# A GNN layer: three source tiles of 32 in each lap copied from SBUF by VectorE and ScalarE, where there were two, with address lists loaded in two parts

**Profile.** The page is one execution under the profiler, slowest core; times in us unless marked ns, Lnnn a source line. Parts: engine busy times, 40 slices in busy tenths (PEclk is TensorE's granted clock), DMA queues, the critical chain, the costliest instruction groups (busy, mean ns, idle before and its releaser), DMA issues.

```text
span 1934.8 us, 59734 instructions
## 1 busy us (share of the span) xinstructions
PE 1404.6 (73%) x10272; PEld 1254.7 (65%) x10272; DVE 1421.4 (73%) x7986; ACT 1143.4 (59%) x7077; POOL 1413.2 (73%) x1480
## 2 busy tenths in 40 slices
PE   5777776777777777777767677777677677768776
PEld 5766666666766667676656566666666666657665
DVE  3497777777777677767777787878778778778784
ACT  2376655566566566555655565656656656656662
POOL 1677777777777777777777777777777777777773
PEclk8798878787788787777788988888878879888887
DMA  8833323333232333233332233323323333333331
GB/s 204 253 94 88 84 78 83 83 80 83 78 85 81 81 83 82 77 83 83 82 80 77 77 83 82 83 78 83 84 80 84 82 79 83 84 81 82 84 82 45
DMA packets 172303, 170.99 MB, mean 88 GB/s; under 512 B 71163, under 2 KB 135092, under 8 KB 171844
## 3 DMA queue, kind: packets, MB, share of 16 engines
q0 software_dynamic: 46944, 96.24, 19.0%
q1 hardware_dynamic: 111300, 64.35, 12.1%
q10 hardware_dynamic: 13698, 7.28, 1.8%
HBM read 151.34 MB, written 16.36 MB: 87 GB/s over the span
## 4 chain that ended last, share of the span: by engine, by line
POOL 63%; issue 22%; DMA 7%; DVE 3%; PE 2%; DVEq 1%; POOLq 1%; SPq 0%; ACT 0%; ACTq 0%
POOL ag L298 63%; DMA ag<-src_table,slot_idx 4%; DMA src_table<-ag 2%; DVE hid L400 1%; DVEq L271 1%; DVE own_x L276 1%; DMA dst_table<-hid 1%; DMA xc<-x_t 1%; POOLq L230 0%; PE bank L461 0%; PE bank L336 0%; POOLq L295 0%; PE bank L353 0%; DMA dst_table<-picks 0%; DMA own_columns<-resid 0%
## 5 line engine op out<-in xcount | busy, mean ns | idle before, releaser
L298 POOL DMA_INDIRECT ag<-src_table,slot_idx x1467 | 1406.7, 959 | 497.0 <-issue 435.3
L276 DVE COPY own_x<-xc 64x4 uint8 x6144 | 675.6, 196 | 139.1 <-issue 134.5
L286 ACT ACTIVATE own_x<-xc 64x4 uint8 x6144 | 638.5, 190 | 202.5 <-issue 200.4
L336 PE MATMUL bank<-picked,picks 128*128 128x128 f32 x3128 | 556.9, 330 | 36.4 <-ACT picks L368 27.4
L353 PE MATMUL bank<-oh,hid 128*128 128x96 f32 x3128 | 512.3, 317 | 58.8 <-ACT hid L378 57.6
L353 PEld LDWEIGHTS bank<-oh,hid 128*128 128x128 f32 x3128 | 471.0, 231 | 89.1 <-ACT hid L378 66.2
L336 PEld LDWEIGHTS bank<-picked,picks 128*128 128x128 f32 x3128 | 480.1, 233 | 58.3 <-ACT picks L368 26.3
L378 ACT ACTIVATE hid<-hid 128x512 f32<-128x512 f32 x343 | 215.4, 628 | 396.6 <-DVE hid L400 395.6
L322 PE MATMUL bank<-ident_bf,oh 128*96 128x128 bf16 x1564 | 187.4, 252 | 344.3 <-DVE oh L386 343.8
L322 PEld LDWEIGHTS bank<-ident_bf,oh 128*96 128x96 bf16 x1564 | 134.8, 144 | 413.5 <-DVE oh L386 389.7
L400 DVE TENSOR_TENSOR hid<-bank,ag 128x512 f32<-128x512 f32 (+1 forms) x391 | 257.2, 658 | 186.9 <-DMA ag<-src_table,slot_idx 163.3
(11 more groups left out here) (62 smaller groups left out, 389.3 us busy)
## 6 DMA issues: line engine op xcount, KB each, us to landing
picks<-edge_t SPq DMA_DIRECT2D x391, 64.0 KB
ag<-src_table,slot_idx POOLq DMA_INDIRECT x1467
picked<-dst_table SPq DMA_DIRECT2D x391, 48.0 KB
src_table<-ag SPq DMA_DIRECT2D x25, 256.0 KB, 4.9
dst_table<-picks SPq DMA_DIRECT2D x17, 256.0 KB, 4.5
xc<-x_t ACTq DMA_DIRECT2D x8, 400.0 KB, 15.7
resid<-x_rows SPq DMA_DIRECT2D x24, 128.0 KB
out<-resid ACTq DMA_DIRECT2D x24, 128.0 KB
```

Source lines behind the costliest of these rows:

```text
L276: done = copy(own_x[:, 1 - par, c:c + 1].bitcast(u8), xc[0:D, :].bitcast(u8)[:, ds(offset, 4)])
L286: return nc.scalar.activation(to, of, ACT.Copy)
L298: pool.indirect_dma_start(out=ag[:, k, j * DH:(j + 1) * DH], out_offset=None, in_=src_table, in_offset=bass.IndirectOffsetOnAxis(ap=slot_i ...
L336: last = nc.tensor.matmul(ps_h[q][:, j * DH:(j + 1) * DH], picks[:, r, j * P:(j + 1) * P], picked[:, r, :], start=True, stop=j < own)
```

**Old kernel.**

| | before |
|---|---|
| time, median of 3 runs | 1938.56 us (1938.1 to 1983.2) |
| the profiled execution's own time | 1936.61 us |
| its span in the profile | 1934.8 us |
| mean granted TensorE clock | 0.828 of full speed |
| PE / PEld busy | 1404.6 us (73%) / 1254.7 us (65%) |
| DVE (VectorE) busy | 1421.4 us (73%) |
| ACT (ScalarE) busy | 1143.4 us (59%) |
| POOL (GpSimd) busy | 1413.2 us (73%) |
| gathers (indirect DMAs on GpSimd) | 1467 |
| column copies on VectorE / ScalarE | 6144 / 6144 |

**Task.**

```python
# x (12500, 64), src and dst (200000,), dst sorted, edge_attr_32 (200000, 32)
msg_in = jnp.concatenate([nodes[row], nodes[col], edge_features], axis=-1)   # row = src, col = dst
messages = relu(msg_in @ mW1 + mb1) @ mW2 + mb2
aggregated = jax.ops.segment_sum(messages, col, num_segments=nodes.shape[0])
upd_in = jnp.concatenate([nodes, aggregated], axis=-1)
x = _layernorm(x + relu(upd_in @ uW1 + ub1) @ uW2 + ub2, axis=-1)
```

**Modification.** In each lap three tiles instead of two aren't gathered: the last tile of groups 1, 3 and 5, in place of the last two tiles of group 4. So 384 columns a lap are copied instead of 256, 48 in each group instead of 32; VectorE copies 20 of them (16 before) and ScalarE 28 (16 before). The list in HBM holds the column's address in SBUF (`4 * node + x_at`) instead of its offset (`4 * node`), so that the address arithmetic of each copy is gone from the code. Each engine loads its part of the list into registers by two instructions instead of one: 12 addresses ahead of the wait of the relu (ScalarE) or of the addition (VectorE), and the rest, 16 or 8, behind it; all copies follow behind both. The relu is split in two in three groups of a lap instead of one.

```diff
@@ -37,12 +37,13 @@
 UPD_LAP = ITERS - CHUNKS + TAIL
 TB = 4
 TSTEPS = -(-BLOCKS // TB)
-OWN_K = 4
-OWN_TILES = 2
-OWN_AT = (TPG - OWN_TILES) * DH
+OWN_OF = (0, 1, 0, 1, 0, 1, 0, 0)
+OWN_TILES = sum(OWN_OF)
 OWN = OWN_TILES * P
 OWN_N = OWN // UNROLL
-OWN_DVE = 16
+OWN_DVE = 20
+DVE_AHEAD = 12
+ACT_AHEAD = 12
 XPARTS = 8
 XP = NODES // XPARTS
 ASLOTS = UNROLL
@@ -107,6 +108,7 @@
         agg_t = sb("agg_t", [DH, NODES])
         xc = sb("xc", [P, NODES])
         resid = sb("resid", [P, BLOCKS * D])
+        x_at = nc.lookup_mloc(xc).addr
 
 
         src_idx = sb("src_idx", [P, TILES + TPG], i32)
@@ -139,7 +141,7 @@
 
         dst_g = resid[0:GROWS, 0:GPP * GE].bitcast(i32)
         dst_g_real = resid[0:GROWS, GPP * GE:2 * GPP * GE]
-        own_i = resid[0:ITERS + 1, 3 * GPP * GE:3 * GPP * GE + OWN].bitcast(i32)
+        own_i = resid[0:ITERS + 1, 3 * GPP * GE - OWN:3 * GPP * GE].bitcast(i32)
         base_all = resid[:, 2 * GPP * GE:2 * GPP * GE + GROUPS]
 
         a_out = [ag[:, n, :] for n in range(ASLOTS)]
@@ -240,11 +242,11 @@
 
         def gathered_tiles(k):
 
-            return TPG - OWN_TILES * (k == OWN_K)
+            return TPG - OWN_OF[k]
 
         def has_own(k, lap):
 
-            return k == OWN_K and not (isinstance(lap, int) and lap == 0)
+            return OWN_OF[k] > 0 and not (isinstance(lap, int) and lap == 0)
 
         def fetch_own_list(sp, lap, par):
 
@@ -252,7 +254,7 @@
 
         def load_own(sp, k, lap, par):
 
-            if k == OWN_K + 1 and not (isinstance(lap, int) and lap == ITERS - 1):
+            if k == 5 and not (isinstance(lap, int) and lap == ITERS - 1):
                 if not (isinstance(lap, int) and lap == 0):
                     sp.wait_ge(s_own_dve, lap * UNROLL)
                     sp.wait_ge(s_own_act, lap * UNROLL)
@@ -263,28 +265,33 @@
             if k == 0:
                 eng.wait_ge(s_own_list, (lap + 1) * 16)
 
-        def own_columns(eng, et, k, lap, par, a, b, copy, s_done):
-
-            if isinstance(lap, int) and lap == ITERS - 1:
-                return
+        def own_places(et, k, lap, par, a, b):
+
+            if a == b or isinstance(lap, int) and lap == ITERS - 1:
+                return []
             at = k * OWN_N
-            offsets = nc.values_load_multi_w_load_instructions(
-                own_list[0:1, par, at + a:at + b], engines=(et,), min_val=0, max_val=4 * (N_NODES - 1),
-                skip_runtime_bounds_check_because="four times the number of a node")[1]
-            for n, offset in enumerate(offsets):
-                c = at + a + n
-                done = copy(own_x[:, 1 - par, c:c + 1].bitcast(u8), xc[0:D, :].bitcast(u8)[:, ds(offset, 4)])
-            done.then_inc(s_done, 1)
-
-        def own_columns_dve(k, lap, par):
-
-            own_columns(nc.vector, ET.DVE, k, lap, par, 0, OWN_DVE, nc.vector.tensor_copy, s_own_dve)
-
-        def own_columns_act(k, lap, par):
+            return nc.values_load_multi_w_load_instructions(
+                own_list[0:1, par, at + a:at + b], engines=(et,), min_val=x_at, max_val=x_at + 4 * (N_NODES - 1),
+                skip_runtime_bounds_check_because="the address of a node's column in xc")[1]
+
+        def own_columns(k, lap, par, a, places, copy, s_done):
+
+            at = k * OWN_N + a
+            for n, place in enumerate(places):
+                done = copy(own_x[:, 1 - par, at + n:at + n + 1].bitcast(u8),
+                            xc[0:D, :].bitcast(u8)[:, ds(place - x_at, 4)])
+            if places:
+                done.then_inc(s_done, 1)
+
+        def own_columns_dve(k, lap, par, places):
+
+            own_columns(k, lap, par, 0, places, nc.vector.tensor_copy, s_own_dve)
+
+        def own_columns_act(k, lap, par, places):
 
             def copy(to, of):
                 return nc.scalar.activation(to, of, ACT.Copy)
-            own_columns(nc.scalar, ET.Activation, k, lap, par, OWN_DVE, OWN_N, copy, s_own_act)
+            own_columns(k, lap, par, OWN_DVE, places, copy, s_own_act)
 
         def gather(pool, g, k, lap, par, tiles=TPG):
 
@@ -331,7 +338,8 @@
             wait(pe, s_edge[r], n * 16)
             wait(pe, s_window[r], n * 16)
             wait(pe, s_pre, g - 1)
-            own = TPG - OWN_TILES if has_own(k, lap) else TPG
+            own = gathered_tiles(k) if has_own(k, lap) else TPG
+            before_k = sum(OWN_OF[:k])
             for j in range(TPG):
                 last = nc.tensor.matmul(ps_h[q][:, j * DH:(j + 1) * DH], picks[:, r, j * P:(j + 1) * P],
                                         picked[:, r, :], start=True, stop=j < own)
@@ -340,7 +348,7 @@
                         pe.wait_ge(s_own_dve, lap * UNROLL)
                         pe.wait_ge(s_own_act, lap * UNROLL)
                     last = nc.tensor.matmul(ps_h[q][:, j * DH:(j + 1) * DH],
-                                            own_x[:, par, (j - own) * P:(j - own + 1) * P],
+                                            own_x[:, par, (before_k + j - own) * P:(before_k + j - own + 1) * P],
                                             w_src[0:D, :], start=False, stop=True)
             last.then_inc(s_h, 1)
 
@@ -372,8 +380,9 @@
             q = k % 2
             wait(act, s_pre, g + 1)
             if has_own(k, lap):
-                act.activation(hid[:, q, OWN_AT:], ps_h[q][:, OWN_AT:], ACT.Relu)
-                act.activation(hid[:, q, 0:OWN_AT], hid[:, q, 0:OWN_AT], ACT.Relu).then_inc(s_relu, 1)
+                at = gathered_tiles(k) * DH
+                act.activation(hid[:, q, at:], ps_h[q][:, at:], ACT.Relu)
+                act.activation(hid[:, q, 0:at], hid[:, q, 0:at], ACT.Relu).then_inc(s_relu, 1)
                 return
             act.activation(hid[:, q, :], hid[:, q, :], ACT.Relu).then_inc(s_relu, 1)
 
@@ -396,7 +405,7 @@
             wait(dve, s_gathered[k], gathered_of(k, lap) - 16 * missing)
             wait(dve, s_h, g + 1)
             wait(dve, s_agg, g - 1)
-            w = OWN_AT if has_own(k, lap) else TPG * DH
+            w = (gathered_tiles(k) if has_own(k, lap) else TPG) * DH
             dve.tensor_tensor(hid[:, q, 0:w], ps_h[q][:, 0:w], ag[:, k, 0:w], ALU.add).then_inc(s_pre, 1)
 
         def next_indices(sp, k, lap, par):
@@ -1004,9 +1013,11 @@
                         own_listed(act, k, i)
                         if exists(g + 1):
                             copy_oh(g + 1, (k + 1) % UNROLL)
+                        places = own_places(ET.Activation, k, i, par, OWN_DVE, OWN_DVE + ACT_AHEAD)
                         if exists(g):
                             relu(g, k, i)
-                        own_columns_act(k, i, par)
+                        places += own_places(ET.Activation, k, i, par, OWN_DVE + ACT_AHEAD, OWN_N)
+                        own_columns_act(k, i, par, places)
                         if before(c) and k == 0:
                             act_square(c - 1)
                         elif before(c) and k == 2:
@@ -1053,7 +1064,7 @@
             dve.scalar_tensor_tensor(dst_g_real, dst_g, float(N_NODES), dst_g, ALU.is_lt, ALU.mult
                                      ).then_inc(s_base, 1)
             dve.wait_ge(s_own, 16)
-            dve.tensor_scalar(own_i, own_i, 4.0, None, ALU.mult).then_inc(s_own_4, 1)
+            dve.tensor_scalar(own_i, own_i, 4.0, float(x_at), ALU.mult, ALU.add).then_inc(s_own_4, 1)
             dve.wait_ge(s_base, 1)
             dve.tensor_scalar(base_f[:, :], base_mn[:, :], float(LAST_BASE), None, ALU.min
                               ).then_inc(s_win, 1)
@@ -1106,11 +1117,13 @@
                         own_listed(dve, k, i)
                         if exists(g + 2):
                             one_hot(g + 2, (k + 2) % UNROLL)
+                        places = own_places(ET.DVE, k, i, par, 0, DVE_AHEAD)
                         if exists(g):
                             add_source(g, k, i)
+                        places += own_places(ET.DVE, k, i, par, DVE_AHEAD, OWN_DVE)
                         if not (isinstance(g, int) and g < 2):
                             add_window(g - 2, (k - 2) % UNROLL, bases[k])
-                        own_columns_dve(k, i, par)
+                        own_columns_dve(k, i, par, places)
                         if before(c) and k == 1:
                             dve_variance(c - 1)
                         elif before(c) and k == 3:
@@ -1209,9 +1222,9 @@
         "x_t": np.ascontiguousarray(x_p.T),
         "src_first": np.ascontiguousarray(src_tiles[:, :UNROLL * TPG]),
         "src_all": src_tiles,
-        "src_own": np.concatenate([
-            src_p.reshape(ITERS, UNROLL, TPG, P)[:, OWN_K, TPG - OWN_TILES:, :].reshape(ITERS, OWN),
-            np.zeros((1, OWN), src_p.dtype)]),
+        "src_own": np.concatenate([np.concatenate(
+            [src_p.reshape(ITERS, UNROLL, TPG, P)[:, k, TPG - OWN_OF[k]:, :].reshape(ITERS, OWN_OF[k] * P)
+             for k in range(UNROLL)], axis=1), np.zeros((1, OWN), src_p.dtype)]),
```

**Effect.** The kernel now needs 1.2% less time.

| | before | after |
|---|---|---|
| time, median | 1939.19 us (8 runs) | 1915.15 us (8 runs, 1908.55 to 1922.86) |
| ratio, 95% interval | | 0.9878 (0.9858 to 0.9898) |
| profiled execution's own time, and its span | 1936.61, 1934.8 us | 1905.15, 1903.4 us |
| gathers, mean of one | 1467, 959 ns | 1419, 967 ns |
| last gather ends at | 1911.2 us | 1861.5 us |

What follows compares the result with a forecast made beforehand. GpSimd's gathers were taken as the bound: 48 gathers fewer at 1.26 us save 60 us, 1938.6 - 60 = 1878 us, plus 2 us for collisions. Predicted 1880 us, between 1868 and 1918.

Steps and rivals of the forecast that it cites:

- sign: Whole kernel: faster by over 2% given 0.76, within 2% 0.12, slower 0.12.
- One gather fewer a lap takes 60 us off GpSimd's path: GpSimd's gathers: one gather fewer in each of 48 laps, 1.26 us each with issue, saves 60 us.
- a group comes down to 4.57 us: Gather groups: the other engines keep to a group of 29/8 x 1.26 = 4.57 us.
- Without its register operation a copy takes 63 ns on ScalarE and 70 ns on VectorE: Column copies: without the 35 ns register operation, 63 ns instead of 98 on ScalarE, 70 instead of 110 on VectorE.
- 1.76 us for 28 copies: ScalarE's column copies: 28 take 1.76 us a group if the sequencer sets the pace; 16 took 1.57 us.
- The rival that was named, a pace set by the engine: ScalarE's copies stay at 98 ns, its group takes 5.05 us, the kernel about 2050 us; slower was given 0.12.
- ScalarE's group takes 3.9 us, 4.1 us with the update, under 4.57, so GpSimd stays the bound: ScalarE's group: 3.3 - 1.57 + 1.76 + 0.43 = 3.9 us, 4.1 us with node update, so GpSimd stays the bound.
- The update's 0.15 us: ScalarE's group: the node update adds 0.15 us, bringing 3.9 us to 4.1 us.
- The second load costs at most 0.43 us: ScalarE's second list load: at most 1.02 us, beside a one-hot copy of 0.59 us, so it adds at most 0.43 us.

**Why the prediction was right in its sign and wrong in its size.**

The time fell from 1939.2 to 1915.2 us, by 24 us; 59 us were forecast, from 48 gathers of 1.26 us fewer, with the other engines keeping up. The main cause of what was measured: the 48 gathers do go, and the last one ends 50 us earlier, but in the laps that also carry the node update the other engines no longer keep up with GpSimd: a group takes 4.789 us there and its gathers 4.627 us. 41.9 us of work are left behind the last gather instead of 23.6 us. The profiled executions account for 60 - 10 (slower gathers) - 18 (work left over) = 31 us. The other 7 us or so, between this and the 24 us of the medians, belong to executions that left no trace.

1. *One gather fewer a lap takes 60 us off GpSimd's path, if a group comes down to 4.57 us.* Right in kind. In the first half a group takes 4.590 us. Over the run the last gather ends 49.7 us earlier. The missing 10 us are slower gathers: the mean of one rose from 959 to 967 ns, 11.9 us over 1419 of them. With the list of addresses alone put into the kernel before, the mean rose to 980 ns and the kernel took 1967.5 us instead of 1941.6.

2. *Without its register operation a copy takes 63 ns on ScalarE and 70 ns on VectorE.* Right for VectorE, 74 ns where it was 110; wrong for ScalarE, 96 ns with the operation and without, so that this term of the sum, 1.76 us for 28 copies, measured 2.68 us. The rival that was named, a pace set by the engine, was true, but its price of 2050 us was not. It added 0.43 us a group for the second list load, and that did not come: the idle time of issue ahead of ScalarE's copies did not grow, it fell from 200 to 86 us over the whole run.

3. *ScalarE's group takes 3.9 us, 4.1 us with the update, under 4.57, so GpSimd stays the bound.* This is the step that failed. The sum was too small, through the 63 ns: from the relu at 1005.86 to the end of the next one-hot copy at 1010.18 a plain group measured 4.32 us, a slack of 0.25 us and not 0.67. And the conclusion doesn't follow from the sum: in the update laps ScalarE is busy or at issue for 4.32 us of a group as a mean, still under 4.57, and yet a group took 4.789. The update's 0.15 us (0.17 measured) was taken as a mean, on one engine alone, without the order in which the engines wait for each other. The update's relu stood behind 28 copies, TensorE waited 2.2 us for it once a lap, and the next group's products stood behind that.

4. *The lost time is a matter of slack and order in the update laps, shown three ways.* With the update's relu put ahead of the copies, and nothing left out, the kernel took 1890.8 us, and the tail behind the last gather was 23.5 us; the copies still took 96 ns each. With 12 of ScalarE's 28 copies left out it took 1886.5 us. With 12 of VectorE's 20 left out, and with them its second list load, 1883.0 us. As either engine's relief cures it, the cause is neither engine's total but the chain through ScalarE, TensorE and VectorE. How much each wait on this chain is worth by itself was not measured. That copies of 63 ns would have cured it too is likely, since they would have freed 0.92 us a group and the 12 left out freed 1.15 us (an estimate).

5. *The second load costs at most 0.43 us.* It cost less, but only because of the addresses: with the offsets put back and all else kept, the kernel took 2097.4 us, ScalarE being the chain. The forecast counted the register operations as time of the copies; their larger cost is that they keep ScalarE's sequencer from reaching the next load while copies still run (0.05 us ahead of the last copy's end instead of 0.96 us).

**What to carry to other kernels.**

Before a sequencer operation is priced as the pace of a stream of small instructions, look at the distance from one start to the next on that engine and ask if the engine alone would have it: here ScalarE's copies kept 96 ns and VectorE's went from 110 to 74 ns. What an unburdened sequencer brings may lie behind the stream, in loads that run beside it. A sum of one engine's work that stays under the bound does not show that the bound holds. When an engine's slack in a group shrinks to a few tenths of a microsecond, judge the laps with extra work by their own timeline, and put what other engines wait for ahead of the bulk work: that one move was worth 24 us, as much as the whole change.

**What the runs showed of the hardware.**

- A VectorE comparison with two operands in SBUF (the one-hot, 0.55 us) slows a GpSimd indirect DMA that it meets, by up to 0.6 us. Which gathers it slows depends on what VectorE did just before. In all eight traces a one-hot that starts 400 to 100 ns ahead of a gather's start slows it, by 22 to 330 ns. For one-hots that start 0 to 170 ns behind a gather's start: in the six traces without register operations the gather was slowed, by 414 to 592 ns, in 174 of the 177 cases in which VectorE went over to the one-hot at once from the instruction ahead of it, and in none of the 56 in which VectorE had been idle for 31 ns or more. In the two traces with a register operation ahead of each copy it was slowed in 2 of 75 and in none of 23. So a change that made VectorE's copies quicker made the two-tile kernel 1.3% slower (1967.5 against 1941.6 us), and putting the operations back in the three-tile kernel brought the time that its gathers of over 1 us take above the usual from 33 to 14 us.
- A list load's time grows with the registers: on VectorE 0.60 us for 8, 0.85 us for 12 and 1.10 us for 16, on ScalarE 0.78 us for 12 and 1.02 us for 16 (medians).
- ScalarE's small copies keep 96 ns from one start to the next in all eight traces, with a 35 ns register operation ahead of each or without.
